# The last dense unit of a mixture-of-experts kernel, divided at column 384 instead of 256

**Profiler page.** How to read it: one execution, slowest core, us unless ns; L and a number is a source line. 1 busy time by engine, 2 the same in 40 slices (tenths; PEclk the granted TensorE clock), 3 DMA queues, 4 the chain that set the end, 5 groups by cost and what they waited for, 6 DMA issues and landing times.

```text
span 120.5 us, 2049 instructions
## 1 busy us (share of the span) xinstructions
PE 108.8 (90%) x588; PEld 85.5 (71%) x588; DVE 83.3 (69%) x285; ACT 61.9 (51%) x154; POOL 49.1 (41%) x64
## 2 busy tenths in 40 slices
PE   5689799996999999999999998699999987999960
PEld 5577578983999779886768554478888865574640
DVE  0879899988966856997889986833435220629982
ACT  0254769949955689437241125347768662130400
POOL 1449145999424422420000077677710000377600
PEclk9999999999999999999999999999999999999997
DMA  3899992000000000002029812113894111012114
GB/s 102 241 292 288 377 421 120 5 0 3 0 0 0 0 5 0 0 0 90 0 71 308 317 33 68 44 59 77 85 60 95 44 45 50 22 48 61 44 24 174
DMA packets 8075, 11.06 MB, mean 92 GB/s; under 512 B 1416, under 2 KB 5512, under 8 KB 8064
## 3 DMA queue, kind: packets, MB, share of 16 engines
q1 hardware_dynamic: 6464, 8.87, 21.7%
q0 software_dynamic: 736, 1.51, 8.2%
q10 hardware_dynamic: 864, 0.56, 1.7%
HBM read 9.14 MB, written 1.79 MB: 91 GB/s over the span
## 4 chain that ended last, share of the span: by engine, by line
issue 29%; PE 28%; POOL 18%; DMA 11%; DVE 6%; SPq 3%; ACT 2%; POOLq 1%
POOL hr L433 9%; PE bank L1062 6%; PE bank L1076 6%; DMA ex<-experts_in 6%; POOL ex_lo L418 4%; POOL yg L440 3%; DMA cx<-ctx_in 3%; PE bank L987 3%; PE bank L989 3%; PE bank L988 3%; DMA yg<-y_dram,pos_id 2%; POOL x L425 2%; PE bank L1074 2%; PE bank L1226 1%; ACT n L833 1%
## 5 line engine op out<-in xcount | busy, mean ns | idle before, releaser
L433 POOL DMA_INDIRECT hr<-xf_dram,row_id x15 | 14.5, 964 | 19.6 <-DVE row_id L683 15.4
L925 ACT ACTIVATE hid<-bank 128x512 f32<-128x512 f32 (+1 forms) x17 | 9.6, 571 | 19.8 <-PE bank L989 13.6
L412 POOL TENSOR_TENSOR rstd<-ve,mhalf 128x2 f32<-128x2 f32 x16 | 11.0, 693 | 18.7 <-DVE ve L502 18.4
L1226 PE MATMUL bank<-hid,ex 128*128 128x512 f32 (+1 forms) x36 | 15.4, 549 | 0.3 <-DVE hid L724 0.3
L440 POOL DMA_INDIRECT yg<-y_dram,pos_id x8 | 7.6, 950 | 18.4 <-DMA y_dram<-ys 16.3
L724 DVE TENSOR_TENSOR hid<-hid,bank 128x512 f32<-128x512 f32 (+1 forms) x17 | 10.9, 652 | 5.5 <-PE bank L989 3.7
L987 PE MATMUL bank<-xfT_hi,ex_hi 128*128 128x512 f32 x32 | 14.4, 451 | 0.0
L706 DVE TENSOR_TENSOR bhid<-bhid,bank 128x256 f32<-128x256 f32 x15 | 6.3, 421 | 9.3 <-ACT bhid L904 9.1
L989 PE MATMUL bank<-xfT_hi,ex_lo 128*128 128x512 f32 x32 | 12.6, 393 | 0.0
L988 PE MATMUL bank<-xfT_lo,ex_hi 128*128 128x512 f32 x32 | 12.5, 391 | 0.0
L418 POOL TENSOR_TENSOR ex_lo<-ex,ex_hi 128x512 fp32r<-128x512 f32 x8 | 10.0, 1270 | 5.6 <-ACT ex_hi L822 5.6
(11 more groups left out here) (146 smaller groups left out, 247.8 us busy)
## 6 DMA issues: line engine op xcount, KB each, us to landing
ex<-experts_in SPq DMA_DIRECT2D x4, 768.0 KB, 9.2
pall<-p_dram SPq DMA_DIRECT2D x8, 256.0 KB, 4.8
x<-x_in SPq DMA_DIRECT2D x4, 128.0 KB, 3.0
cx<-ctx_in SPq DMA_DIRECT2D x4, 128.0 KB, 3.6
w<-w_in SPq DMA_DIRECT2D x2, 256.0 KB, 4.2
y_dram<-kv SPq DMA_DIRECT2D x8, 64.0 KB, 2.4
y_dram<-ys SPq DMA_DIRECT2D x7, 64.0 KB, 1.5
wa<-wa_in SPq DMA_DIRECT2D x1, 256.0 KB, 3.7
```

Source lines behind the costliest of these rows:

```text
L412: pool.tensor_tensor(rstd[:, norm, tok(b)], ve[:, norm, tok(b)], mhalf[:, :], ALU.pow).then_inc(rstd_done[norm], 1)
L433: pool.indirect_dma_start(gathered(j), None, xf_dram[:, :], bass.IndirectOffsetOnAxis(row_id[:, j:j + 1], 0)).then_inc(ld_chunk[j // CHUNK ...
L1226: mm = pe.matmul(y_bank(v, i)[:, tokens], ex[:, v, cut], hid[:, u % HID_SLOTS, tokens], start=(c == 0), stop=(c == ECH - 1))
```

**Starting point.**

| what | value |
|---|---|
| median of 3 runs | 122.42 us (122.26 to 123.65) |
| the profiled execution's own time | 122.23 us |
| its span in the profile | 120.5 us |
| TensorE (PE) busy | 108.8 us, 90% |
| VectorE (DVE) busy | 83.3 us, 69% |
| ScalarE (ACT) busy | 61.9 us, 51% |
| GpSimd (POOL) busy | 49.1 us, 41% |
| mean granted TensorE clock | 0.993 of full speed |

**Computes.**

```python
scores = jnp.einsum('btd,ed->bte', x, gate_w)
topk_scores, topk_idx = jax.lax.top_k(scores, 2)
topk_probs = jax.nn.softmax(topk_scores, axis=-1)
total_probs = jnp.sum(jax.nn.one_hot(topk_idx, E) * topk_probs[..., None], axis=-2)
h12 = jnp.einsum('btd,ehd->bteh', x, w12)
h1, h2 = (h12[..., :H], h12[..., H:])
hidden = jax.nn.silu(h1) * h2
expert_out = jnp.einsum('bteh,edh->bted', hidden, w3)
y = jnp.sum(total_probs[..., None] * expert_out, axis=-2)
# x + tanh(g_ffn) * y, for B, T, D = 4, 256, 128; H = 256; E = 8
```

**Patch.**

`parts` gives the column parts of the last unit. They become columns 0 to 383 and 384 to 511, where they were 0 to 255 and 256 to 511. Everything that goes by `parts` follows: `silu`, `hidden`, the products of units 14 and 15 in `expert_out`, and the sum in `add_expert`. The two stores of the dense half are divided at the same column, so the first moves 192 KB and the second 64 KB, where each moved 128 KB. The number of instructions stays as it was.

```diff
         def parts(u):
 
-            return (slice(0, T), slice(T, HALF)) if u == UNITS - 1 else (slice(0, HALF),)
+            return (slice(0, T + P), slice(T + P, HALF)) if u == UNITS - 1 else (slice(0, HALF),)
...
+            first, rest = parts(UNITS - 1)
             sp.wait_ge(acc_done, E)
-            sp.dma_start(out[:, 0:T], acc[:, 0:T]).then_inc(out_done, 16)
+            sp.dma_start(out[:, first], acc[:, first]).then_inc(out_done, 16)
             sp.wait_ge(acc_done, E + 1)
-            sp.dma_start(out[:, T:HALF], acc[:, T:HALF]).then_inc(out_done, 16)
+            sp.dma_start(out[:, rest], acc[:, rest]).then_inc(out_done, 16)
             sp.wait_ge(out_done, 16 * 3)
```

**Forecast.** The prediction took the kernel to be bound by VectorE, then by one store where the change acts. Sum unchanged, shorter last store: 0.1 to 0.2 us less, forecast 122.27 us, range 121.95 to 122.65, chance 0.98 of same.

**After the run.** About level: a run takes 0.31% more time than it did.

The changed kernel took 122.45 us (median of 14 runs, 122.24 to 123.68), the kernel before 122.25 us in the 14 runs beside it. The ratio is 1.0031, with a 95% interval of 1.0015 to 1.0046: a little slower, by 0.2 to 0.6 us. In the later rerun beside an experiment the ratio of the same kernel was 1.0015 (0.9988 to 1.0041).

The account below looks back on a forecast made before the run.

Parts of the forecast that it names:

- The sum on VectorE was to end where it did: Last unit's dense sum on VectorE: same fixed costs and dependent steps, each pair still 0.83 us, ending near 118.34 us.
- A fixed cost of 0.147 us and 1.04 ns a column: VectorE operations: line from 0.681 us for 512 columns and 0.414 for 256, giving 0.55 us for 384, 0.28 for 128.
- the first part becomes ready perhaps 0.2 us later: TensorE's last products: first part ready about 116.5 us, still before VectorE takes it up at 116.68, so no delay.
- 64 KB instead of 128 KB at the end: Last store: 0.19 us instead of 0.38 at 343 GB/s, ending at 119.4 to 119.6 us where 119.7 stood.
- The way to the other side: Larger first store still occupies DMA engines, TensorE's weight-load-bound short products delay VectorE 0.2 us: 122.6 us; no separate chance.

**Why the forecast of a small gain was wrong.**

The main cause of the measured outcome is that the first part of the last unit comes from TensorE later, and VectorE now waits for it. The last expert has four products on TensorE, in this order: unit 14 for the first part of the columns, unit 14 for the second, unit 15 for the first, unit 15 for the second. Each is two instructions in the trace, and the first part is ready after the third product, that is after six instructions. Unit 14's products cover 512 columns together wherever the division is; the division at 384 puts 128 more columns of unit 15 ahead of the semaphore that VectorE waits for. The six instructions took 1.77 us in the changed kernel and 1.53 us in the kernel before; all eight took 1.97 us in both. VectorE begins the first multiply 1.86 us after the first product began (two profiled executions of the changed kernel), where kernels that wait neither for TensorE nor for late rows begin it 1.61 to 1.64 us after that point; 1.64 us is the kernel before with only its last store cut to 64 KB. That is 0.2 us on the path to the end, and the medians of 14 runs differ by 0.20 us, 122.45 against 122.25; the ratio, 1.0031 (1.0015 to 1.0046), says 0.2 to 0.6 us.

Four runs bear this out. With the first part's products moved ahead of the second's, in the changed kernel, the wait was gone and the ratio was 1.0000 (0.9976 to 1.0024), which overlaps the changed kernel's interval but is centred on no loss. The same order of products in the kernel before gave 1.0006 (0.9974 to 1.0039), so the order is no gain in itself. With the first part's products put last in the kernel before, parts and stores untouched, VectorE waited 0.43 us and the ratio rose to 1.0042 (1.0021 to 1.0063). With only the stores put back to 128 KB each, the changed kernel stayed at 1.0032 (1.0004 to 1.0060). So the wait and the direction of its effect are shown, by the traces and by the run that lengthened it; its exact size isn't (below).

Point by point:

- **The sum on VectorE was to end where it did, near 118.34 us.** Wrong as a point in time (118.47 us against 118.34 us in the profiles), right for its length: both parts together took 1.67 us, and 1.66 us before. A fixed cost of 0.147 us and 1.04 ns a column gave 0.55 and 0.28 us for 384 and 128 columns, and the trace shows 0.55 and 0.28. What moved was its start.
- **"the first part becomes ready perhaps 0.2 us later, about 116.5, still before the 116.68 at which VectorE takes it up."** This is the step that failed. The delay was sized right: 1.77 us after the first product against 1.53 us, which from the 114.77 us of the kernel before gives 116.54 us. The mark it was held against was wrong. Just before the multiply VectorE adds the second half's gathered rows. The 116.68 us stood in an execution where these came 0.34 us late, and that delay was read as slack. In this one execution the forecast would have held: a first part ready at 116.54 us could be taken up at 116.63 us (an estimate). Over the eight profiled executions of all these kernels the second rows' addition began 0.45 to 0.60 us after the first product in six, and 0.85 and 1.08 us after it in two; VectorE takes up the multiply 1.05 us after that beginning at the earliest. So in six of eight it is free at about 1.50 to 1.66 us, before a first part of 384 columns can be taken up (1.86 us) and about together with one of 256 (1.53 us and the same 0.09 us to take it up, 1.62 us, an estimate). The two with late rows hide the loss.
- **64 KB instead of 128 KB at the end were to take 0.19 us less, and 0.1 to 0.2 us of it to arrive.** Mis-sized. With the last store of the kernel before cut to 64 KB alone, it landed 1.6 us after its issue against 1.7 us, and the span ended 2.04 us after VectorE's last add against 2.16 us: about 0.1 us, with a ratio (0.9994, 0.9967 to 1.0021) that can't confirm it. In the changed kernel the 64 KB ran directly behind 192 KB and landed 1.7 us after their issue. From VectorE's last add to the end of the profiled execution passed 3.84 or 3.85 us in the three kernels with stores of 192 and 64 KB, 3.89 to 3.92 us in the four with two of 128 KB, and 3.79 us where only the last store was cut. So about 0.05 us arrived, a quarter of the 0.19 us, and the wait of 0.2 us outweighs it.
- **The way to the other side** that was named, a larger store in front of the short one and TensorE holding VectorE back by 0.2 us, is what happened. Its reason on TensorE was wrong: the short products cost nothing extra, for the eight took 1.97 us in either division. It is the 128 more columns in unit 15's first product, ahead of the semaphore that VectorE waits for. The larger store in front did take most of the short store's gain, but by itself it made nothing slower.

After the last bytes have moved, at 119.7 us, the span of the kernel before still runs 0.8 us. The Trainium skill ("DMA: Bandwidth & Descriptors", section "Anatomy of one DMA — SWDGE (gpsimd) path", written for transfers that GpSimd issues) puts a fixed cost of about 2.0 us on a transfer whatever its size, most of it the confirmation that the last byte has landed. For these stores, issued by SyncE, the trace agrees that the size counts for little, with 1.6 us for 64 KB and 1.7 us for 128 KB from issue to landing. It doesn't show most of that time behind the last byte: the last store of the kernel before was issued at 118.37 us, moved its bytes from 119.1 to 119.7 us and landed near 120.1 us, which leaves about 0.7 us ahead of the first byte and 0.4 us behind the last. The same page of the Trainium skill, section "Queues, rings and completion order", says that a DMA engine takes the descriptors of one ring in order; the unbroken 262 KB of the two stores fit that, without proving it.

What stays open: how large the loss is. Where VectorE would otherwise start at the later of 1.62 us and the moment that it is done with the rows, the wait until 1.86 us costs 0.20 to 0.24 us in six of eight executions and nothing in the two with late rows, 0.17 us on average (an estimate); less the 0.05 us of the stores that leaves 0.12 us, a ratio of 1.0010. The rerun's 1.0015 (0.9988 to 1.0041) agrees with that. The first measurement, 1.0031, is three times it, and its lower bound, 1.0015, lies just above it. Eight executions are few for the share of late rows, and whether something small besides the wait adds to the loss isn't settled.

**What to carry to other kernels.**

When work is divided in unequal parts, the consumer's first step waits for the larger part: a division that makes the last piece short moves the readiness of the first piece by the columns that are put ahead of it. Before a consumer's start is taken as slack, look at what released it: if that was a DMA that happened to be late, work out from the durations when the engine is free with the data in time. And if the first part has to be large, order its products ahead of those of the part that is needed later.

**What the runs showed of the hardware.**

- The start of the multiply relative to the first product varied between executions by half a microsecond (1.61 to 2.13 us) with the landing of gathered rows, in kernels that differ only behind that point. Their addition began 0.45 to 0.60 us after the first product in six executions and 0.85 and 1.08 us after it in two. The gather itself took 2.52 to 2.57 us in the five executions whose chain of waits shows it, late or not; what differed was GpSimd's start on the last gather, 1.99 to 2.00 us ahead of the first product in the six and 1.74 and 1.47 us ahead in the two. One profile doesn't say which of two paths is the usual one.
- Halving the last store took 0.1 us off the time from VectorE's last add to the end of the execution (3.89 to 3.79 us), and only 0.05 us (3.84 us) when 192 KB ran right ahead of it, while the 64 KB less, at the 343 GB/s of the busiest slice of the last store in the kernel before, would be 0.19 us.
